# Splitting five weight units earlier, keeping gelu results in PSUM and reordering one block of products in a fused perceiver layer

### What does this kernel compute?

```python
def _fwd(x, ...):                      # second block, d = 512, 16 heads
    Q, K, V = _ln(x @ Wq + bq, ..), _ln(x @ Wk + bk, ..), _ln(x @ Wv + bv, ..)
    phi_Q, phi_K = tanh(Q @ Wfq + bfq) + 1.0, tanh(K @ Wfk + bfk) + 1.0
    ...
    KV, Ksum = einsum('bhkd,bhke->bhde', pKw, Vh), sum(pKw, axis=2)
    num = einsum('bhqd,bhde->bhqe', pQ, KV)
    den = einsum('bhqd,bhd->bhq', pQ, Ksum)[..., None] + 1e-06
    out = num / den
    a = _ln(out, ga, ba)
    h = a + (gelu(a @ W1 + b1, approximate=False) @ W2 + b2)      # W1 512 x 2048, W2 2048 x 512
    return h + x
x = x + cross_attention(_layernorm(x), ctx_512, ...)
x = x + _fwd(_layernorm(x), ...)
x = x + routed_experts(_layernorm(x), gate_w, experts)            # Sinkhorn gates, top 8 tokens per expert
```

### Which lines change?

GpSimd now takes the low halves of units 17 to 21 and none later; before it took 20, 23, 26 and 29 of the MLP's second half, so VectorE alone does those from 22 on. Both engines' programs, and ScalarE's, take units 17 to 21 up during the end of the attention instead of behind it. Gelu is written back to its PSUM bank instead of to the SBUF buffer `g32`, which is gone; ScalarE, not VectorE, makes its high half, behind the high half of one weight unit, and VectorE's subtraction reads PSUM. TensorE's wait before it writes a bank again is on the low half (`g_ready`). `split_behind(u)`, the last unit split behind gelu step u, was 18, 19, 20, 23, 25, 27, 33, 35 for u = 0 to 7 and is 22, 23, 24, 25, 27, 31, 33, 35. On TensorE, tile 1's products by queries go ahead of the first early W1 product of tile 0.

```diff
--- before.py
+++ after.py
@@ -70,7 +70,7 @@
 QUADS = 4
 
 
-POOL_UNITS = {1, 2, 3, 4, 5, 7, 8, 10, 12, 14, 15, 16} | {u for u in range(20, U_EXP) if u % 3 == 2}
+POOL_UNITS = {1, 2, 3, 4, 5, 7, 8, 10, 12, 14, 15, 16, 17, 18, 19, 20, 21}
 
 BORROWED = (U_EXP, U_EXP + 1)
 
@@ -90,9 +90,7 @@
 
 
 def split_behind(u):
-    if u < 3:
-        return U_MLP + 4 + u
-    return splittable(U_W1[u]) if u >= 6 else U_MLP + 3 + 2 * u
+    return splittable(U_W1[u])
 
 
 def build(nc, d, out):
@@ -168,7 +166,6 @@
         kn = kv[:, 0:W].rearrange("p (t f) -> p t f", t=T)
         kv = kv.rearrange("p (b c w) -> p b c w", b=BC, c=DC)
         sv = place(T * DC * KVW).rearrange("p (t c w) -> p t c w", t=T, c=DC)
-        g32 = place(W).rearrange("p (s f q) -> p s f q", s=2, f=2)
         DENSE_PRODUCTS = DENSE * T
         kept = area[:, 0:DENSE_PRODUCTS * D].rearrange("p (n f) -> p n f", n=DENSE_PRODUCTS)
         at[0] = max(at[0], DENSE_PRODUCTS * D)
@@ -305,7 +302,7 @@
         ex_mm, sv_ready = sem("ex_mm"), sem("sv_ready")
         kv_mm, kv_block, kv_ready, nd_mm = sem("kv_mm"), sem("kv_block"), sem("kv_ready"), sem("nd_mm")
         early_mm, early_ready, early_T, h1_mm = sem("early_mm"), sem("early_ready"), sem("early_T"), sem("h1_mm")
-        g_raw, g_ready = sem("g_raw"), sem("g_ready")
+        g_raw, g_high, g_ready = sem("g_raw"), sem("g_high"), sem("g_ready")
         gl_mm, gates_ready = sem("gl_mm"), sem("gates_ready")
         cs_mm, sink_done, gates_mm, picks_ready, picks_mm = (
             sem(n) for n in ("cs_mm", "sink_done", "gates_mm", "picks_ready", "picks_mm"))
@@ -463,9 +460,11 @@
             rsqrt("v", 0)
             lows(15)
             rsqrt("v", 1)
-            lows(16)
-            for t in range(T):
-                rsqrt("o", t)
+            lows(17)
+            rsqrt("o", 0)
+            lows(19)
+            rsqrt("o", 1)
+            lows(21)
             for t in range(T):
 
                 pool.wait_ge(norm_ready["o"], t + 1)
@@ -634,11 +633,13 @@
             key_features(0)
             highs(15)
             second_blocks(0)
-            highs(16)
+            highs(17)
             key_features(1)
-            highs(17)
+            highs(19)
             second_blocks(1)
+            highs(20)
             norm_high("o", 0)
+            highs(21)
             for t in range(T):
                 act.wait_ge(xn_added[t], 1)
             for n in range(EARLY):
@@ -651,13 +652,18 @@
                     act.wait_ge(h1_mm, u + 1)
                 else:
                     act.wait_ge(unit_mm, U_W1[u] + 1)
-                if u >= 2:
-                    act.wait_ge(g_ready, u - 1)
+                h1 = bank(H1_BANKS[u % 4])
                 for o in range(2):
                     f = 2 * u + o
-                    ins = act.activation(g32[:, u % 2, o, :], bank(H1_BANKS[u % 4])[:, o * TOK:(o + 1) * TOK], ACT.Gelu,
-                                         bias=b1c[:, f:f + 1])
+                    part = h1[:, o * TOK:(o + 1) * TOK]
+                    ins = act.activation(part, part, ACT.Gelu, bias=b1c[:, f:f + 1])
                 ins.then_inc(g_raw, 1)
+                if u < MLP_UNITS - 1:
+                    highs(min(done[0], split_behind(u)))
+                act.wait_ge(g_raw, u + 1)
+                if u >= G_SLOTS:
+                    act.wait_ge(unit_mm, U_W2[u - G_SLOTS] + 1)
+                act.copy(gT[:, u % G_SLOTS, 0], split(h1, 2)).then_inc(g_high, 1)
                 highs(split_behind(u))
 
             def raw_copy(t):
@@ -975,12 +981,9 @@
 
             for u in range(MLP_UNITS):
 
-                dve.wait_ge(g_raw, u + 1)
-                if u >= G_SLOTS:
-                    dve.wait_ge(unit_mm, U_W2[u - G_SLOTS] + 1)
-                after(edge(dve.tensor_copy(gT[:, u % G_SLOTS, 0], g32[:, u % 2])))
-                dve.tensor_tensor(gT[:, u % G_SLOTS, 1], g32[:, u % 2], gT[:, u % G_SLOTS, 0].bitcast(fp32), ALU.subtract)\
-                    .then_inc(g_ready, 1)
+                dve.wait_ge(g_high, u + 1)
+                dve.tensor_tensor(gT[:, u % G_SLOTS, 1], split(bank(H1_BANKS[u % 4]), 2),
+                                  gT[:, u % G_SLOTS, 0].bitcast(fp32), ALU.subtract).then_inc(g_ready, 1)
                 lows(split_behind(u))
 
             def x2(t):
@@ -1375,8 +1378,8 @@
                 ins.then_inc(early_T if t == 0 else h1_mm, 1)
 
             whole_product = [(0, 0), (0, 1), (1, 0)]
+            by_queries(1)
             early_product(0, 0, whole_product)
-            by_queries(1)
             early_product(1, 0, whole_product)
             early_product(2, 0, whole_product)
             early_transposes(0, 0)
@@ -1396,7 +1399,7 @@
             for what, u in MLP_ORDER[EARLY:-SKEW]:
                 if what == "w1":
                     if u >= 4:
-                        pe.wait_ge(g_raw, u - 3)
+                        pe.wait_ge(g_ready, u - 3)
                     else:
                         pe.wait_ge(early_ready, T * EARLY)
                     stationary(U_W1[u], chunks_of(H1_BANKS[u % 4]), xT)
```

### Where does the old version spend its time?

One profiled execution on the slowest core, in us unless ns is written; L12 is line 12 of the kernel. 1 busy time (PEld: TensorE's weight loads), 2 busy tenths in 40 slices (PEclk: granted clock), 3 DMA queues, 4 the chain that ended last, 5 costly groups with the idle time before them and its releaser, 6 DMA issues.

```text
span 189.3 us, 2750 instructions; the slowest of 8 cores (185.6 to 189.3 us)
## 1 busy us (share of the span) xinstructions
PE 170.6 (90%) x1022; PEld 133.8 (71%) x1022; DVE 118.8 (63%) x248; ACT 78.7 (42%) x142; POOL 55.7 (29%) x57
## 2 busy tenths in 40 slices
PE   7999979797999998986989997999249999999993
PEld 2589626485789976876969897888137888887641
DVE  1644064888896664775650999983495656557913
ACT  2263327361575905451125992570661513121220
POOL 1255050686265527730150083526001010000000
PEclk9999888999999999997999999999966999999999
DMA  4899999999956353630003263689999000000003
GB/s 127 247 235 338 380 313 302 254 360 261 284 199 206 87 206 111 213 123 0 0 2 114 83 211 89 216 259 320 326 347 338 35 0 0 0 0 3 0 0 111
DMA packets 9101, 31.72 MB, mean 168 GB/s; under 512 B 1144, under 2 KB 1528, under 8 KB 8832
## 3 DMA queue, kind: packets, MB, share of 16 engines
q1 hardware_dynamic: 9088, 31.55, 52.5%
HBM read 31.02 MB, written 0.52 MB: 167 GB/s over the span
## 4 chain that ended last, share of the span: by engine, by line
PE 64%; DVE 15%; DMA 7%; ACT 5%; issue 4%; SPq 3%; POOL 0%; DVEq 0%
PE banks L1146 26%; PE banks L1114 8%; DMA stage<-in_weights 7%; PE banks L1361 6%; DVE ring L352 5%; PE banks L1082 5%; PE banks L1086 3%; PE banks L1238 2%; DVE gT L982 2%; PE banks L1492 2%; SPq L407 2%; DVE gT L981 2%; ACT ring L490 2%; DVE bn_all L710 1%; PE banks L1225 1%
## 5 line engine op out<-in xcount | busy, mean ns | idle before, releaser
L358 POOL TENSOR_TENSOR ring<-stage,ring 128x512 fp32r<-128x512 f32 x32 | 44.5, 1416 | 53.7 <-ACT ring L490 53.7
L490 ACT CAST ring<-stage 128x1024 fp32r<-128x1024 f32 x35 | 36.1, 1057 | 4.5 <-DMA stage<-in_weights 4.5
L1146 PE MATMUL banks<-ring,xT 128*128 128x512 f32 x144 | 37.0, 399 | 0.0
L1146 PE MATMUL banks<-ring,gT 128*128 128x512 f32 x96 | 26.1, 425 | 6.1 <-DVE gT L982 6.1
L1146 PEld LDWEIGHTS banks<-ring,xT 128*128 128x128 f32 x144 | 26.2, 188 | 6.2 <-issue 1.2
L352 DVE TENSOR_TENSOR ring<-stage,ring 128x1024 fp32r<-128x1024 f32 x20 | 26.2, 1322 | 3.3 <-ACT ring L490 3.0
L1146 PEld LDWEIGHTS banks<-ring,gT 128*128 128x128 f32 x96 | 19.0, 206 | 10.5 <-DVE gT L982 6.5
L1114 PE MATMUL banks<-xT,ring 128*128 128x256 f32 x168 | 21.5, 284 | 1.0 <-DVE ring L352 1.0
L1114 PEld LDWEIGHTS banks<-xT,ring 128*128 128x128 f32 x168 | 21.0, 191 | 1.8 <-DVE ring L352 1.2
L497 ACT CAST xT<-banks 128x256 fp32r<-128x256 f32 x16 | 5.2, 376 | 17.0 <-PE banks L1086 17.0
L1361 PE MATMUL banks<-ring,xT 128*128 128x256 f32 x72 | 10.9, 310 | 1.1 <-ACT xT L497 1.1
(11 more groups left out here) (190 smaller groups left out, 238.6 us busy)
## 6 DMA issues: line engine op xcount, KB each, us to landing
stage<-in_weights SPq DMA_DIRECT2D x42, 512.0 KB, 10.5
area<-in_ctxT SPq DMA_DIRECT2D x4, 512.0 KB, 12.4
area<-in_ctx SPq DMA_DIRECT2D x2, 1024.0 KB, 17.5
rows<-in_weights SPq DMA_DIRECT2D x4, 512.0 KB, 9.6
rows<-in_rows SPq DMA_DIRECT2D x3, 512.0 KB, 23.4
res<-in_x SPq DMA_DIRECT2D x2, 256.0 KB, 3.3
cst<-in_consts SPq DMA_DIRECT2D x1, 469.5 KB, 17.3
out<-res SPq DMA_DIRECT2D x1, 256.0 KB, 2.2
```

What stands on the lines that cost most here:

```text
L358: return eng.tensor_tensor(half(u, 1)[:, f], stage[:, u % STAGES, f], half(u, 0)[:, f].bitcast(fp32), ALU.subtract)
L490: act.copy(half(u, 0), stage[:, u % STAGES, :]).then_inc(hi_split, 1)
L1146: ins = pe.matmul(out_, x(l, k), half(u, w)[:, k * D:(k + 1) * D], start=(first and k == 0 and n == 0), stop=(last and k == 1 and n == len ...
```

### How long did it take before?

| what | value |
|---|---|
| measured, median of 3 | 189.22 us (189.19 to 190.69) |
| profiled execution, span of its slowest core (core 2) | 189.3 us |
| spans of the other cores | 185.6 to 186.5 us |
| TensorE matmul busy | 170.6 us (90%) |
| VectorE busy | 118.8 us (63%) |
| ScalarE busy | 78.7 us (42%) |
| GpSimd busy | 55.7 us (29%) |
| chain that ended last, by engine | PE 64%, DVE 15%, DMA 7%, ACT 5% |

### What happened to the run time?

Change in run time: -4.6%.

The changed kernel takes 180.97 us in the median of four executions against 189.20 before, measured side by side; 180.52 us without the one disturbed execution, a ratio of 0.954 with a 95% interval of 0.949 to 0.960. The profiled execution was measured at 180.52 us; its slowest core (core 1) spans 178.7 us and the others 176.5 to 177.8. TensorE is busy 166.7 us of it (93%), VectorE 108.0 (60%), ScalarE 82.7 (46%), GpSimd 55.6 (31%). In the chain that ended last TensorE has 81%, and no DMA is left in it. Some executions of any of these kernels are disturbed, with one die at a lower clock; the ratios and the times given for the experiments are of the others.

The account below looks back on a forecast made before the run. TensorE bounds the kernel except in two MLP waits. Sum: 189.2 - 6.1 - 1.0 - 2.5 - 0.3 + 1.2 + 0.5 = 181.0 us; taken as 181.2, range 178.8 to 185.2.

Parts of the forecast that it names:

- The chain of events: Attention's end to MLP: splitting units 17 to 21 there lets five transfers run at 90 to 100 us, ending gelu 7's wait.
- land near 118 us: Weights before gelu 6: 3.1 MB, up to unit 31, take 10 us at 312 GB/s from near 108 us.
- wait for the last gelu: TensorE in the MLP: the 6.11 us wait for the last gelu's low half goes, -6.1 us.
- wait for a low half: TensorE in the MLP: the other wait, 1.02 us for a low half, goes, -1.0 us.
- clock behind the wait: Behind the last gelu's wait: clock stood at 0.73 for 10 us; without the wait some 2.5 us come back.
- products by queries earlier: TensorE, tile 1: its earlier products by queries give perhaps 0.3 us.
- first W2 product later: MLP start: a high half and a copy after gelu 0, ahead of the subtraction, delay the first W2 product about 1.2 us.
- splits delaying the attention's end: Attention's last steps: splits placed among them may delay those by 0.5 us.
- The strongest counter-case, a slower kernel at 191 us: MLP: late unit 31 makes two gelus queue behind DMA; 6 us stay, longer gelu chain adds 2; slower had chance 0.03.

### Why was the prediction right?

**The cause.** The time fell by 8.7 us (189.2 to 180.5) because splitting units 17 to 21 during the attention's end lets the weight transfers run earlier. Before, the last gelu stood in ScalarE's program behind three weight splits whose DMAs were late, and TensorE waited 3.2 to 6.1 us a core for it; after, no core waits there. The early splits alone, with nothing else of the change, took 180.56 us against 189.2 (ratio 0.953, 0.949 to 0.957); the whole change has the ratio 0.954. That the transfers matter and not just the placing of the split work is shown by holding only the DMAs from unit 26 on until about 107 us, with the splits of all units up to 25 as early as in the changed kernel: 184.38 us, with waits of 0.4 to 3.2 us a core back. That takes back 3.8 of the 8.6 us that the early splits brought on that chip. It is less than all most likely because even then the queue was fed faster: the first of the three late units was split at 131.1 us before in the mean of the cores, at 126.4 with the hold and at 119.8 without it. How the other 4.8 us divide was not tested.

**The chain of events was the forecast one**, read from three facts of the profile before: nearly no DMA traffic (share 0.05) from 90 to 100 us, a wait of 4.95 us on DMA in front of a weight split, and the last gelu right behind that split. The forecast that the first of the three late units (unit 31) would land near 118 us was close: on seven cores it was split at 118.8 to 120.1 without a wait. On the slowest core its split waited until 122.16, 4 us behind the forecast. It cost nothing there, as the gelu behind it had slack.

**Some terms were mis-sized, and the errors cancelled.** The prediction came to 181.0 us by this sum; beside it what was measured:

| term | predicted | measured |
|---|---|---|
| wait for the last gelu | -6.1 | 3.2 to 6.1 a core, mean 4.1; gone |
| wait for a low half | -1.0 | 0.4 to 1.0 a core; gone |
| clock behind the wait | -2.5 | -1.3 (0.5 to 2.2) with the wait filled by zeros |
| products by queries earlier | -0.3 | about -1.0 in the traces |
| first W2 product later | +1.2 | +0.5 of wait, +0.8 in all, on every core |
| splits delaying the attention's end | +0.5 | +0.2 in the mean of three traces each, within their spread |

The largest slip is the first: 6.1 us was the wait of core 2, whose profiled span of 189.3 us stood 2.8 us above every other core. In 11 other runs of the same kernel, measured at 188.6 to 190.3 us, the slowest core spans 186.6 to 188.4 us. The profile after shows the normal distance: 180.52 us measured, 178.7 span. So the slowest span fell by about 8 to 9 us, not by the 10.6 that the two profiled spans differ. That a sum with terms of one outlying core met the measured time within a microsecond is in part luck.

In the mean of the cores the profiled spans fell by 9.1 us, from 186.5 to 177.4, and the traces place all of it. The MLP's stream begins 1.6 us earlier, about 1.0 of that by the products by queries. Up to its last W1 product it gains 0.65 more: the wait for a low half is gone, and the wait for the first gelu is new. From there to the first transposes of tile 0's result TensorE takes 9.7 us instead of 16.45: 4.1 of the 6.75 are the wait for the last gelu, 2.7 are matmuls that ran at a low clock. Behind that point the two kernels take 44.0 and 43.9 us.

**The clock** was granted 0.73 from 140 to 150 us on core 2, behind TensorE's wait of 6.11 us, a mix of its two levels of 1.2 and 2.4 GHz, and 1.00 on the slowest core after the change. The prediction took the whole deficit of that one core as time. Filling the wait with matmuls on zeros held the clock at 1.00 and gained 1.3 us (0.5 to 2.2). Two things make it less than 2.5. The 12 matmuls behind the wait, 3.0 us at full clock, took 5.49 us on core 2 but 4.4 to 5.3 on the others. And on six cores the clock had fallen ahead of the wait already (the 18 matmuls there took 4.90 us instead of 4.27), where slower work only shortened the wait.

**The gelu path through PSUM was over-weighed as a cost** (1.2 us, measured 0.8 with its wait of 0.5) **and left out as a gain.** Alone, on the kernel before, it gave 187.0 us against 189.2 (two runs), most likely because VectorE loses the 0.42 us cast and its subtraction reads PSUM. Beside a working GpSimd the cast and the subtraction from SBUF had taken 1.4 to 1.5 and 1.7 us instead of 0.42 and 0.69; the one from PSUM took 0.69 us all 64 times with the gelu path alone, also beside GpSimd (on core 0 at 108.57 us, with GpSimd at work from 108.14 to 110.69). The Trainium skill, page "SBUF — State Buffer", section "SBUF: two separate sides", says that VectorE in a two-port mode, or with two SBUF inputs against a GpSimd instruction that reads SBUF, and GpSimd hold a shared pair of ports in turn, each for a whole instruction. This case's rows agree: each stretched instruction (1.44 and 1.68 us) lost 1.0 us, less than one of GpSimd's undisturbed subtractions takes (1.25 us, four in 4.99). Yet the relief is worth nothing once the transfers are early: the early splits alone, at 180.56 us, were as fast as the whole change, and giving three late units back to GpSimd left the ratio at 0.952. What the reordered products by queries gain (about 1.0 us), the gelu path then costs (0.8 us), so the two other parts of the change cancel.

**The strongest counter-case, a slower kernel at 191 us, did not come**: unit 31 now stands ahead of gelu 6, and a late unit 31 would have held two gelus. It was 1.0 us late for ScalarE on one core, which TensorE never saw. It came in part where the transfers were held: unit 31 made ScalarE wait 7.77 us, and both gelus were late, by 2.0 and 1.2 us for TensorE.

### What carries over to other kernels?

When an engine waits for a compute step at the end of a stage, follow the order of that engine's program back to the DMA in front of it, and then look in the stretches before for idle DMA time: what holds the staging buffers there is the thing to move. Take the size of a wait from all cores and not from the slowest core of one profiled execution, and check that core's span against the others first. Compare two executions by the time between the same two points of the program, not by absolute times: what lies ahead differs from one execution to the next. Two cures of one wait do not add up, so each part of a change is worth what it removes after the other.

### What was not expected of the hardware?

Some 4.5 us of matmuls on zeros in a wait keep the granted clock at 1.00 and speed the real ones behind it (3.01 against 5.49 us for 12), but the gain on the chip was 1.3 us only. A subtraction on VectorE of 128 x 512 floats with one operand in PSUM instead of SBUF takes the same 0.69 us, and it kept to that beside a working GpSimd, where the one with both operands in SBUF took up to 1.76. The wait of 0.5 us at the start of the stream does not come from the read of PSUM: a weight unit's high half (1.05 us) and the gelu's (0.60 us) on ScalarE now stand between the gelu and the subtraction.
